# A gated cross-attention and mixture-of-experts block: tile addresses, a short unit in another bank, and reordered first products

## What was changed

- The tiles in SBUF are declared in another order: the weight and activation tiles that TensorE reads come ahead of the small tiles of odd sizes, so that every tile declared before them has a size that is a multiple of 64 bytes; `fold` is gone.
- The short unit's gate/up product is written to a bank of the up pair instead of the gate bank; its down product with the low weights takes 128 rows instead of 64.
- The 20 rows of router logits are copied as 128 rows and transposed whole; high and low parts are added on VectorE after it, not in the product with `fold`.
- The high parts of sequence 1 are made by blocks in two banks; the router's and the first gate's products with high parts go ahead of those with low parts, and the first block of the first up product ahead of the logits' transposes.
- x and the context of the first two sequences are loaded in halves on two queues.
- `blk_w` has 128 rows, zeros below the eighth. GpSimd splits the router's weights without its wait for `xq_ready`, and its first weight subtraction waits for the second context's `cq_ready`.
- In each down product the output of block 0 is finished before the last two matmuls of block 1. Units 6 and 10 have the plain order, `attend(2)` follows `up(11)`, and two steps of ScalarE change places.
- Four more dummy matmuls stand ahead of `attend(1)`.

Below, the moved declarations are shown as added ones only, and context is mostly left out.

```diff
+        mix_b = sb("mix_b", [P, MOE, HN])
+        sg_b = sb("sg_b", [P, HN])
+        w_raw = sb("w_raw", [P, RING, WC])
+        w_hi = sb("w_hi", [P, 2, WC], F32R)
+        w_lo = sb("w_lo", [P, 2, WC], F32R)
+        silu = sb("silu", [P, 2, HN])
+        a_hi = sb("a_hi", [P, 2, HN], F32R)
+        a_lo = sb("a_lo", [P, 2, HN], F32R)
+        fin = sb("fin", [P, 2, HN])
...
-        blk_w = sb("blk_w", [CB, HALVES, P])
+        blk_w = sb("blk_w", [P, HALVES, P])
...
-        lg_rows = sb("lg_rows", [2 * GP, HN])
+        lg_rows = sb("lg_rows", [P, HN])
...
+        lg_low = sb("lg_low", [P, HT, GP])
...
-        fold = sb("fold", [2 * GP, GP])
...
-        Y2T = (OUT[0], P1, P1, P2)
+        Y2T = (OUT[0], None, P1, P2)
+        Y2T1 = (P1, OUT[1])
...
-        y2t_psum, h_hi_done, h_lo_done = sem("y2t_psum"), sem("h_hi_done"), sem("h_lo_done")
+        y2t_psum, h_hi_first = sem("y2t_psum"), sem("h_hi_first")
+        h_hi_done, h_lo_done = sem("h_hi_done"), sem("h_lo_done")
...
-            sp.dma_start(x[:, 0:1, :], xs[:, 0:1, :]).then_inc(x_landed[0], 16)
-            load_x(1)
+            for b in range(HB):
+                sp.dma_start(x[:, BT * b:BT * b + 1, :], xs[:, BT * b:BT * b + 1, :]).then_inc(x_landed[b], 16)
+                sp.dma_start(cw[:, b, 0], ctx_t[:, b, 0]).then_inc(ctx_landed[b], 16)
...
+            nc.gpsimd.memset(blk_w[:], 0.0)
...
-            nc.gpsimd.tensor_tensor(fold[:], eye[0:2 * GP, 0:GP], eye[0:2 * GP, GP:2 * GP], ALU.add)
...
             def low_d(n):
-                rows, at = (LAST, GUL) if n % UNITS == SHORT else (P, GU)
+                at = GUL if n % UNITS == SHORT else GU
...
-                nc.gpsimd.tensor_tensor(w_lo[0:rows, n % 2, GU:WC], w_raw[0:rows, n % RING, at:at + D],
-                                        w_hi[0:rows, n % 2, GU:WC].bitcast(F32), ALU.subtract).then_inc(d_lo_done, 1)
+                nc.gpsimd.tensor_tensor(w_lo[:, n % 2, GU:WC], w_raw[:, n % RING, at:at + D],
+                                        w_hi[:, n % 2, GU:WC].bitcast(F32), ALU.subtract).then_inc(d_lo_done, 1)
...
-            pool.wait_ge(xq_ready, 2)
...
+            pool.wait_ge(cq_ready[1], 1)
...
         def _(a):
-            a.dma_start(x[:, 1:BT, :], xs[:, 1:BT, :]).then_inc(x_landed[0], 16)
...
-                a.dma_start(cw[:, b], ctx_t[:, b]).then_inc(ctx_landed[b], 16)
+                a.dma_start(x[:, BT * b + 1:BT * (b + 1), :], xs[:, BT * b + 1:BT * (b + 1), :]).then_inc(x_landed[b], 16)
+                a.dma_start(cw[:, b, 1], ctx_t[:, b, 1]).then_inc(ctx_landed[b], 16)
...
             def copy_x1t(b):
-                a.wait_ge(x1t_psum, b + 1)
+                a.wait_ge(x1t_psum, KC * (b + 1))
...
             def high_h(b):
-                a.wait_ge(y2t_psum, b + 1)
+                a.wait_ge(y2t_psum, KC * (b + 1))
...
+            def high_h_by_blocks(b):
+                ts = slice(b * S, (b + 1) * S)
+                for k, done in enumerate((h_hi_first, h_hi_done)):
+                    a.wait_ge(y2t_psum, KC * b + k + 1)
+                    nc.scalar.activation(h_hi[:, k, ts], Y2T1[k][:, 0:S], ACT.Copy).then_inc(done, 1)
...
-                nc.scalar.activation(lg_rows[:], LOGIT[h][0:2 * GP, :], ACT.Copy).then_inc(logits_copied, 1)
+                nc.scalar.activation(lg_rows[:], LOGIT[h][:], ACT.Copy).then_inc(logits_copied, 1)
...
-                    nc.scalar.activation(silu[0:LAST, n % 2, :], GATE[0:LAST, :], ACT.Silu).then_inc(silu_done, 1)
+                    nc.scalar.activation(silu[0:LAST, n % 2, :], UP[n % 2][0:LAST, :], ACT.Silu).then_inc(silu_done, 1)
...
-            high_h(1)
+            high_h_by_blocks(1)
...
-            copy_xqt(3)
...
+            copy_xqt(3)
...
+            high_a(11)
...
-            high_a(11)
             unit(12)
...
             def max_ctx(b):
-                v.wait_ge(ctx_landed[b], 16)
+                v.wait_ge(ctx_landed[b], 32 if b < HB else 16)
...
             def stats_x(b):
-                v.wait_ge(x_landed[b], 32 if b == 0 else 16)
+                v.wait_ge(x_landed[b], 32 if b < HB else 16)
...
-                nc.vector.tensor_copy(blk_w[:, h, :], blk_c[:, h:h + 1].to_broadcast((CB, P))).then_inc(ctx_blk, 1)
+                nc.vector.tensor_copy(blk_w[0:CB, h, :], blk_c[:, h:h + 1].to_broadcast((CB, P))).then_inc(ctx_blk, 1)
...
+            def low_h_by_blocks(b):
+                ts = slice(b * S, (b + 1) * S)
+                v.wait_ge(h_hi_first, 1)
+                nc.vector.tensor_tensor(h_lo[:, 0, ts], Y2T1[0][:, 0:S], h_hi[:, 0, ts].bitcast(F32), ALU.subtract)
+                v.wait_ge(h_hi_done, b + 1)
+                nc.vector.tensor_tensor(h_lo[:, 1, ts], Y2T1[1][:, 0:S], h_hi[:, 1, ts].bitcast(F32), ALU.subtract)\
+                    .then_inc(h_lo_done, 1)
             def route_compare(h):
...
-                nc.vector.tensor_copy(lg[:], LOGIT_T[h][:, 0:HT * GP].rearrange("p (j g) -> p j g", j=HT)).then_inc(lg_ready, 1)
+                parts = LOGIT_T[h][:].rearrange("p (j r) -> p j r", j=HT)
+                after(did(nc.vector.tensor_copy(lg_low[:], parts[:, :, GP:2 * GP])))
+                nc.vector.tensor_tensor(lg[:], parts[:, :, 0:GP], lg_low[:], ALU.add).then_inc(lg_ready, 1)
...
-                    if n >= 2:
-                        v.wait_ge(a_lo_done, n - 1)
-                    nc.vector.tensor_tensor(UP[n % 2][0:LAST, :], silu[0:LAST, n % 2, :], GATE[LAST:2 * LAST, :], ALU.mult)\
+                    nc.vector.tensor_tensor(UP[n % 2][0:LAST, :], silu[0:LAST, n % 2, :], UP[n % 2][LAST:2 * LAST, :], ALU.mult)\
...
-            low_h(1)
+            low_h_by_blocks(1)
...
-                nc.tensor.matmul(BLK[h][:, P:P + CB], blk_w[:, h, :], eye[0:CB, 0:CB], start=True, stop=True)\
+                nc.tensor.matmul(BLK[h][:, P:P + CB], blk_w[:, h, :], eye[:, 0:CB], start=True, stop=True)\
...
                         last = nc.tensor.transpose(dst[b][:, k * S + jj * P:k * S + (jj + 1) * P], src[:, j, k * P:(k + 1) * P], eye[:])
-                last.then_inc(done, 1)
+                    last.then_inc(done, 1)
...
                 transpose_tokens(b, y2, Y2T, y2t_psum)
+            def transpose_y2_by_blocks(b):
+                pe.wait_ge(y2_ready, b + 1)
+                pe.wait_ge(x1t_copied, 1)
+                for k in range(KC):
+                    for jj, j in enumerate(tiles(b)):
+                        last = nc.tensor.transpose(Y2T1[k][:, jj * P:(jj + 1) * P], y2[:, j, k * P:(k + 1) * P], eye[:])
+                    last.then_inc(y2t_psum, 1)
...
             def router(h):
...
-                pe.wait_ge(gate_split, 1)
...
-                if h == 0:
-                    pe.wait_ge(x1t_copied, 2)
-                else:
-                    pe.wait_ge(h_lo_done, HB * h + 1)
+                pe.wait_ge(h_lo_done, HB * h + 1)
...
+            def first_products():
+                pe.wait_ge(gate_split, 1)
+                pe.wait_ge(gu_lo_done, 1)
+                pe.wait_ge(x1t_copied, 2)
+                pe.wait_ge(h_hi_done, 1)
+                pe.wait_ge(h_hi_first, 1)
+                w = w_gu(0, 0)
+                for k in range(KC):
+                    if k == 1:
+                        pe.wait_ge(h_hi_done, 2)
+                    nc.tensor.matmul(LOGIT[0][:], gate_hl[:, k, :], h_hi[:, k, 0:HN], start=(k == 0), stop=False)
+                    nc.tensor.matmul(GATE[:], w[k][0], h_hi[:, k, 0:HN], start=(k == 0), stop=False)
+                    nc.tensor.matmul(GATE[:], w[k][1], h_hi[:, k, 0:HN], start=False, stop=False)
+                pe.wait_ge(h_lo_done, HB)
+                for k in range(KC):
+                    last = nc.tensor.matmul(LOGIT[0][:], gate_hl[:, k, :], h_lo[:, k, 0:HN], start=False, stop=(k == KC - 1))
+                last.then_inc(logits_ready, 1)
+                for k in range(KC):
+                    last = nc.tensor.matmul(GATE[:], w[k][0], h_lo[:, k, 0:HN], start=False, stop=(k == KC - 1))
+                last.then_inc(gate_done, 1)
             def transpose_logits(h):
...
-                    last = nc.tensor.matmul(LOGIT_T[h][:, jj * GP:(jj + 1) * GP], lg_rows[:, jj * P:(jj + 1) * P], fold[:],
-                                            start=True, stop=True)
+                    last = nc.tensor.transpose(LOGIT_T[h][:, jj * P:(jj + 1) * P], lg_rows[:, jj * P:(jj + 1) * P], eye[:])
...
             def keep_clock_up(count):
...
             def gate(n):
...
-                if n >= 1:
+                if i == SHORT:
+                    pe.wait_ge(a_lo_done, n - 1)
+                elif n >= 1:
...
-                    elif was == SHORT:
-                        pe.wait_ge(act_done, n)
-                    else:
+                    elif was > SHORT:
...
-                three_passes(GATE[:], w_gu(n, 0), tokens(h), True, True).then_inc(gate_done, 1)
+                three_passes(UP[n % 2][:] if i == SHORT else GATE[:], w_gu(n, 0), tokens(h), True, True).then_inc(gate_done, 1)
...
```

(51 more changed lines are left out.)

## What the kernel has to compute

```python
def reference(x, ctx_2048, g_xattn, g_ffn, gate_w, shared_gate_w, wg, wu, wd, swg, swu, swd):
    xn = layernorm(x)
    att = einsum('emk,enk->emn', quant_act_1x128(xn), quant_weight_128x128(ctx_2048))
    x = x + tanh(g_xattn[0]) * att
    h = layernorm(x)
    logits = h @ gate_w.T                          # 8 experts
    top_w, top_i = top_k(softmax(logits), 4)       # scaled to sum 1, scattered into comb
    g = einsum('th,eih->eti', h, wg)               # 8 experts of 176 rows
    u = einsum('th,eih->eti', h, wu)
    y = einsum('eti,ehi->eth', silu(g) * u, wd)
    sh = silu(h @ swg.T) * (h @ swu.T) @ swd.T     # shared expert, 704 rows
    ffn = einsum('te,eth->th', comb, y) + sigmoid(h @ shared_gate_w.T) * sh
    return x + tanh(g_ffn[0]) * ffn
```

## The kernel as it stood

| | |
|---|---|
| median of 3 runs | 189.81 us (189.59 to 190.03) |
| profiled execution | 189.74 us, span 187.9 us |
| TensorE matmul busy | 162.2 us, 86% |
| TensorE weight loads | 123.6 us, 66% |
| VectorE | 130.6 us, 69% |
| ScalarE | 101.3 us, 54% |
| GpSimd | 77.8 us, 41% |
| mean granted TensorE clock | 0.997 |
| chain that ended last | TensorE 73%, VectorE 16%, issue 3%, DMA 3% |

### Its profile

One profiled execution on the slowest core, in us unless ns is written; L12 is line 12 of the kernel. 1 busy time (PEld: TensorE's weight loads), 2 busy tenths in 40 slices (PEclk: granted clock), 3 DMA queues, 4 the chain that ended last, 5 costly groups with the idle time before them and its releaser, 6 DMA issues.

```text
span 187.9 us, 2355 instructions
## 1 busy us (share of the span) xinstructions
PE 162.2 (86%) x714; PEld 123.6 (66%) x715; DVE 130.6 (69%) x280; ACT 101.3 (54%) x217; POOL 77.8 (41%) x90
## 2 busy tenths in 40 slices
PE   0023298999999999999999999999999999999992
PEld 0011144787886687667788878878768888888870
DVE  0799996384878999999988845862478545554553
ACT  2449333278777885546665553595553455445430
POOL 3220325044865454443465433444444654544410
PEclk9999999999999999999999999999999999999998
DMA  4599700000289995222332332502999100000003
GB/s 135 178 405 400 307 2 0 0 3 2 64 228 234 326 400 178 85 58 84 84 87 84 84 84 85 195 5 62 230 240 329 67 2 0 0 0 0 0 0 115
DMA packets 11057, 22.75 MB, mean 121 GB/s; under 512 B 1938, under 2 KB 2194, under 8 KB 11044
## 3 DMA queue, kind: packets, MB, share of 16 engines
q1 hardware_dynamic: 10612, 21.94, 37.9%
q10 hardware_dynamic: 432, 0.66, 1.3%
HBM read 21.51 MB, written 1.09 MB: 120 GB/s over the span
## 4 chain that ended last, share of the span: by engine, by line
PE 73%; DVE 16%; issue 3%; DMA 3%; ACT 1%; POOL 1%; DVEq 1%; ACTq 0%; POOLq 0%
PE bank L988 47%; PE bank L1077 6%; PE bank L1078 6%; PE bank L1081 6%; DMA cw<-ctx_t 3%; DVE bank L760 1%; DVE deq_x L660 1%; PE bank L969 1%; DVE x L677 1%; DVE xq L653 1%; DVE silu L745 1%; PE bank L1017 1%; DVE xc L652 1%; POOL rstd L281 1%; DVE amax_c L570 1%
## 5 line engine op out<-in xcount | busy, mean ns | idle before, releaser
L287 POOL TENSOR_TENSOR w_lo<-w_raw,w_hi 128x512 fp32r<-128x512 f32 (+1 forms) x34 | 42.8, 1258 | 61.4 <-ACT w_hi L416 60.6
L988 PE MATMUL bank<-h_hi,w_hi 128*128 128x512 f32 x132 | 53.8, 408 | 0.7 <-DVE bank L756 0.4
L988 PE MATMUL bank<-h_lo,w_hi 128*128 128x512 f32 x132 | 52.2, 395 | 0.0
L988 PE MATMUL bank<-h_hi,w_lo 128*128 128x512 f32 x132 | 52.1, 395 | 0.0
L437 ACT ACTIVATE a_hi<-bank 128x512 fp32r<-128x512 f32 (+1 forms) x34 | 20.3, 598 | 38.7 <-DVE bank L760 38.1
L293 POOL TENSOR_TENSOR w_lo<-w_raw,w_hi 128x256 fp32r<-128x256 f32 (+1 forms) x34 | 26.0, 765 | 19.5 <-ACT w_hi L420 19.4
L760 DVE TENSOR_TENSOR bank<-silu,bank 128x512 f32<-128x512 f32 x32 | 22.2, 695 | 15.1 <-PE bank L988 13.2
L988 PEld LDWEIGHTS bank<-h_hi,w_hi 128*128 128x128 f32 x132 | 24.8, 188 | 8.2 <-issue 3.1
L769 DVE TENSOR_TENSOR a_lo<-bank,a_hi 128x512 fp32r<-128x512 f32 x32 | 22.1, 689 | 11.5 <-ACT a_hi L437 11.3
L988 PEld LDWEIGHTS bank<-h_hi,w_lo 128*128 128x128 f32 x132 | 24.8, 188 | 6.0
L988 PEld LDWEIGHTS bank<-h_lo,w_hi 128*128 128x128 f32 x132 | 24.8, 188 | 4.9
(11 more groups left out here) (108 smaller groups left out, 173.6 us busy)
## 6 DMA issues: line engine op xcount, KB each, us to landing
w_raw<-w_full SPq DMA_DIRECT2D x32, 384.0 KB, 7.4
mix_b<-rows_dram SPq DMA_DIRECT2D x8, 256.0 KB, 6.5
out_t<-fin SPq DMA_DIRECT2D x4, 256.0 KB, 2.1
mix_b<-rows_dram SPq DMA_DIRECT2D x4, 224.0 KB, 6.2
x<-xs SPq DMA_DIRECT2D x3, 256.0 KB, 7.2
mix_b<-rows_dram SPq DMA_DIRECT2D x4, 192.0 KB, 5.9
mix_b<-rows_dram SPq DMA_DIRECT2D x4, 160.0 KB, 5.9
cw<-ctx_t ACTq DMA_DIRECT2D x2, 256.0 KB, 5.5
```

The source lines that it names most:

```text
L287: nc.gpsimd.tensor_tensor(w_lo[:, n % 2, 0:cols], w_raw[:, n % RING, 0:cols], w_hi[:, n % 2, 0:cols].bitcast(F32), ALU.subtract).then_inc( ...
L988: last = nc.tensor.matmul(out, w[k][a], x_of[k][b], start=(start and k == 0 and i == 0), stop=(stop and k == blocks - 1 and i == 2))
```

## Timing with the edit

New time over old: 0.9769, so faster.

The changed kernel takes 185.44 us (median of 4 runs, 185.31 to 185.47) against 189.8: a ratio of 0.9769, interval 0.9752 to 0.9786. That is 4.4 us less where 4.9 was forecast. The span fell from 187.9 to 183.6 us.

A forecast was written before the change was run, and what follows sets the result against it. TensorE, 86% busy, was taken to set the end once weights flow, with a context load and VectorE ahead of it. Terms 0.4 + 0.7 + 0.6 + 0.6 + 0.9 + 1.7 = 4.9 us gave 184.9 us, range 181.0 to 188.2.

The forecast's parts named there:

- two of its terms of 0.6 us: Head: starting the first products by blocks, 0.6 us; middle: ending the gate product's bank wait after the short unit, 0.6 together.
- Loads: Head: the first context block's load is on the chain for 5.38 us; splitting loads over both queues should give 0.4.
- GpSimd's order: Head: two dequantisation products take 1.34 us beside GpSimd's subtraction; making GpSimd wait for the second context block gives about 0.7.
- First products by blocks: Head: starting the first products by blocks, while the low halves are still being made, gives about 0.6 us.
- The short unit's wait: Middle: the gate product waits 0.42 us for VectorE over a shared bank, at most once per half; 0.6 us together.
- Logits, short products and end: Middle and end: full-row short products, single-pass logits transposes and an earlier first output block give about 0.9 us together, an estimate.
- Spacing: TensorE's products: weight tiles' addresses may widen spacing; 396 gate and up products reaching the down spacing give 1.7 us.
- VectorE's load from 62 to 105 us: Middle: VectorE, 94% busy there, can't follow all of the 6 to 8 us if all 588 products reach bf16's spacing.

## Afterwards

### Why the prediction was right, and where its terms were off

**The main cause.** The kernel got 4.4 us faster by three things: the new addresses, by which the float32 products follow at 0.227 us in place of 0.230 to 0.233; an earlier start of the first unit, by what stands ahead of it (the head); and cheaper transposes of the logits. At the start of the last down product TensorE is 4.17 us ahead, and that divides as follows. Product spacing by addresses: 1.74 us, since with the weights and activations alone put back 32 bytes the last product started 1.74 us later. The head: 0.87 us by GpSimd's later subtraction, found by putting it back, and 0.85 by loads in halves, read from the traces: TensorE's first product, which waits for the first context, starts at 9.39 us and not at 10.24. The whole transposes of the router's logits in the second half: 0.73, also read from the traces (from the start of the last product ahead of them to the first after, 1.31 us before and 0.58 after). The first products by blocks: 0.11, by putting them back. The rest, -0.13, is what remains of short units, other orders and waits. Behind the last unit's products another 0.24 is won: VectorE's last work starts 1.27 us after that down product and not 1.51. These are worths in the changed kernel, and they don't simply add: the same addresses given to the kernel before made its last down product 0.48 us earlier, not 1.74. That a forecast of 4.9 us came so near is in part luck: two of its terms of 0.6 us gave about 0.1 each, and the loads gave 0.85 where 0.4 was taken.

**Loads, forecast 0.4 for splitting them over two queues.** The trace shows 0.85, so this term was less than half of what came. It varies by run: TensorE's product on the first context maxima started between 9.4 and 10.0 us in the kernels with loads in halves, and at 10.2 and 10.3 in the two without. No run took the split out, so that the 0.85 reaches the end whole is not shown by itself; in the kernel with tokens, weights and activations all 32 bytes past, whose units took the same 4.08 us, the first context was 0.58 us late by the loads and the last product 0.82.

**GpSimd's order, forecast 0.7 for making it wait for the second context.** The mechanism was right. With its old order put back, two products of four elements took 1.41 us beside a subtraction of 1.26, against 0.35, and the head lost 0.87 us. The Trainium skill, SBUF — State Buffer, section "Who interferes with whom", says that a VectorE instruction with two SBUF inputs contends with a GpSimd instruction that reads SBUF, and that the port pair they share is an exclusive lock. The trace agrees: the two products ended at 20.34 us and the subtraction at 20.32. All of the 0.87 reached the end. The reading is that it moved every engine alike: a silu on ScalarE, 42.17 us in the changed kernel, came 1.35 us later, TensorE's first down product 1.37, 0.51 of both by that run's loads.

**First products by blocks, forecast 0.6.** It won 0.67 us at the first down product and 0.11 at the end. The step that failed is the assumption that TensorE's lead at its start is a lead of the kernel. With the old order put back, the difference was 0.12 us already at unit 2, where TensorE waits for a silu behind a table load of 1.28 us; that silu started at 42.22 us with the old order and at 42.17 with the new.

**The short unit's wait, forecast 0.6 for moving its product to another bank.** The trace before has that wait once, 0.42 us in the first half, so 0.6 for both halves counted one that was not there. The 0.42 went, but TensorE then waited 0.54 us for the short unit's activations and for VectorE's mixing product (the silu times the weight of its expert) 1.13 in the first half and 0.78 in the second. From unit 21 to unit 24 the lead grew by 0.40 us, of which the spacing alone is 0.3. So the move of the bank, with the full-row short product, is worth about 0.1 there; this is read from the traces, and no run put the bank back. A wait on an engine that is behind moves to the next place where its work is needed. When the kernel before was given the new addresses alone, TensorE came 0.3 us earlier to the old place and its wait there grew from 0.42 to 1.47 us, for VectorE came 0.73 later.

**Logits, short products and end, forecast 0.9 together as an estimate.** The total was near: 0.73 us for the logits in the second half and 0.24 at the end. The first half's logits are part of the lead that was lost later.

**Spacing, forecast 1.7.** The total was met by luck, by errors that cancel. The prediction let the 396 gate and up products reach 0.228 us and the down products stay; from its own rows, 2.80 us for twelve and 1.37 for six, that gives 2.0 us and not 1.7. In fact all went to 0.227: 0.10 us in each of 34 units, 3.4 us if all of it were kept. Half was lost, most of that in the first half of the tokens. The forecast had named the addresses as a guess and VectorE's load from 62 to 105 us as the limit, and both have a part. But a product does not need an operand at a multiple of 64 bytes. With tokens, weights and activations all 32 bytes past, a unit took 4.08 us; with the weights, the activations and the tiles declared between them there and the tokens at 0, 4.19, as in the kernel before. So the cost comes with the 32 bytes between the tokens and that block of tiles. Why is open: the down products read no tokens, only weights and activations, which always moved together, and they too took 0.230 us with the tokens at 0.

**What the middle takes.** TensorE's lead over the kernel before falls from 3.33 us at unit 5 to 1.61 at unit 13. That VectorE has a part in it is shown: with steps of its rounding cut, 0.74 us came back. The forecast for that cut was 1.5 to 3 us, and it failed, because VectorE's time there is in good part spent held while GpSimd subtracts: with less work before it, an untouched step started 0.37 us earlier, grew from 0.97 to 1.36 us and ended, as before, 0.28 us after GpSimd's subtraction. The wait of 1.13 us at unit 6 lies behind such steps too. VectorE's timeline there, and GpSimd's:

```profile
57.64 0.90 DVE L601 COPY blk_w<-blk_c 8x128 f32<-8x128 f32 x1
58.46 0.69 DVE L640 SCALAR_TENSOR_TENSOR safe_x<-amax_x,root 128x4 f32<-128x4 f32 x1
59.18 0.18 DVE L643 RECIPROCAL mul_x<-safe_x 128x4 f32<-128x4 f32 x1
59.28 0.68 DVE L762 TENSOR_TENSOR silu<-bank,mix_b 128x512 f32<-128x512 f32 x1
```

```profile
57.17 1.28 POOL L288 TENSOR_TENSOR w_lo<-w_raw,w_hi 128x512 fp32r<-128x512 f32 x1 [2.63 <-ACT w_hi L423]
58.42 0.72 POOL L294 TENSOR_TENSOR w_lo<-w_raw,w_hi 128x256 fp32r<-128x256 f32 x1
```

The copy takes 0.22 us at the head and the small product 0.16. That these 1.2 us are what TensorE waits for at 60.10 is read from the trace and was not tried. Of the lead of 1.61 us at unit 13 the head's two terms would give 1.72, and the addresses and the first products, by the runs that put them back, 0.19 and 0.09. So about 0.4 us went to something else in the change, or to the way in which these terms meet. Whether it is the new order of units 6, 10 and 11 stays open.

### What to carry to other kernels

Ask of each gain at the head whether it moves every engine or only the one that is ahead: here 0.87 us that moved all of them reached the end whole, and 0.67 that moved TensorE alone shrank to 0.11. Where one engine is busy throughout, look first at how much of its busy time is the length of its own work: steps of 0.16 to 0.42 us that lasted 0.7 to 1.4 were an order problem between two engines, and taking work off the busy one gave back a quarter. Keep tokens, weights and activations at the same offset from a multiple of 64 bytes, as the two fast layouts here did (only offsets of 0 and 32 were tried), and measure the spacing of products from their starts.

### What the runs showed of the hardware that was not expected

- Float32 products of 512 columns, 128 rows and 128 weight columns followed at 0.233 us when tokens started at a multiple of 64 bytes and weights 32 past it, and at 0.227 when both had the same offset, be it 0 or 32. Down products, whose weights and activations both stood at 32, took 0.230 us when tokens stood at 0 and 0.227 when these too stood at 32, so the pair within one product does not tell the whole of it. The granted clock was 1.00 in these stretches, from 140 to 180 us.
- An exponent step on VectorE, 0.42 us when alone, ended 0.28 us after GpSimd's subtraction in two kernels, though it started 0.37 us earlier in one of them.
- bf16 products of the same width follow at 0.22 us. The Trainium skill, TensorE: Matmul & The Clock Gate, section "Wait — 56ns, not 53.3ns?", gives 215.7 ns for 512 columns on a warm array; the bf16 rows agree, and the float32 products here stayed at 227 ns at best.
- The logits' transposes by products with float32 operands ran as two instructions, eight for four tiles in 1.06 us; four whole transposes took 0.60.
